# Gelu, query, key and value products as five one-pass float32r products of exact high and low parts

**Profiler page.** One profiled execution on the slowest core, in us unless ns is written; L12 is line 12 of the kernel. 1 busy time (PEld: TensorE's weight loads), 2 busy tenths in 40 slices (PEclk: granted clock), 3 DMA queues, 4 the chain that ended last, 5 costly groups with the idle time before them and its releaser, 6 DMA issues. The chain is left out here.

```text
span 1944.2 us, 40411 instructions
## 1 busy us (share of the span) xinstructions
PE 1772.3 (91%) x11436; PEld 1197.1 (62%) x11436; DVE 1229.9 (63%) x3493; ACT 1014.0 (52%) x2406; POOL 395.2 (20%) x642
## 2 busy tenths in 40 slices
PE   5799999999999999999999986779999999999995
PEld 4566666666667667667666743346666566666663
DVE  3266776776766767777787664337776566665662
ACT  1245455455454555555545553346656566666662
POOL 6202131131131121221213111112211111211120
PEclk9799999999999999999999987799999999999997
DMA  4212222222232231232222223124443344443431
GB/s 160 60 29 67 78 70 55 73 78 58 62 86 50 64 95 46 69 88 51 72 78 71 62 82 95 32 70 109 110 125 103 97 111 111 107 126 100 113 98 44
DMA packets 170006, 158.23 MB, mean 81 GB/s; under 512 B 33692, under 2 KB 144168, under 8 KB 169768
## 3 DMA queue, kind: packets, MB, share of 16 engines
q1 hardware_dynamic: 159496, 135.39, 25.8%
q0 software_dynamic: 8960, 20.73, 4.8%
q10 hardware_dynamic: 1440, 0.75, 0.1%
HBM read 89.47 MB, written 58.12 MB: 76 GB/s over the span
## 5 line engine op out<-in xcount | busy, mean ns | idle before, releaser
L1018 ACT ACTIVATE prob<-sps 128x324 f32<-128x324 f32 (+1 forms) x1392 | 562.6, 441 | 373.7 <-PE sps L1440 293.8
L1287 DVE TENSOR_REDUCE mxh<-mps 108x1 f32<-108x324 f32 x1152 | 514.8, 487 | 243.3 <-PE mps L1480 239.5
L1480 PE MATMUL mps<-kpack,qpack 96*108 96x324 bf16 x1728 | 384.8, 292 | 29.2 <-PEq L138 11.0
L1440 PE MATMUL sps<-qpack,kpack 128*128 128x324 bf16 (+1 forms) x1344 | 367.4, 312 | 17.6 <-DMA qpack<-mT 6.7
L1480 PEld LDWEIGHTS mps<-kpack,qpack 96*108 96x108 bf16 x1728 | 212.6, 129 | 150.5 <-issue 45.9
L1461 PE MATMUL aps<-prob,v 128*32 128x324 f32 x2688 | 263.6, 458 | 1.7 <-issue 0.7
L1440 PEld LDWEIGHTS sps<-qpack,kpack 128*128 128x128 bf16 (+1 forms) x1344 | 144.7, 112 | 130.9 <-ACT prob L1018 69.0
L1419 PE MATMUL lin<-yT,w 128*128 128x324 f32 x576 | 185.4, 453 | 11.8 <-ACT g L917 9.8
L830 POOL DMA_DIRECT2D att_d<-av x128 | 68.4, 539 | 538.2 <-ACT av L1032 535.8
L1287 DVE TENSOR_REDUCE mxs<-mps 108x2 f32<-108x392 f32 x288 | 160.5, 557 | 15.3 <-PE mps L1480 12.3
L1419 PEld LDWEIGHTS lin<-yT,w 128*128 128x128 f32 x576 | 102.7, 192 | 58.7 <-issue 28.1
(11 more groups left out here) (161 smaller groups left out, 2487.0 us busy)
## 6 DMA issues: line engine op xcount, KB each, us to landing
qpack<-scr_q SPq DMA_DIRECT2D x96, 243.0 KB, 3.3
kpack<-scr_k SPq DMA_DIRECT2D x96, 121.5 KB, 3.4
scr_q<-piece SPq DMA_DIRECT2D x32, 243.0 KB, 2.9
scr_k<-piece SPq DMA_DIRECT2D x32, 243.0 KB, 3.4
kpack<-scr_k SPq DMA_DIRECT2D x96, 81.0 KB, 3.2
att_d<-av POOLq DMA_DIRECT2D x128, 60.8 KB, 2.4
bc<-rec_d SPq DMA_DIRECT2D x96, 81.0 KB
scr_q<-piece SPq DMA_DIRECT2D x32, 162.0 KB, 3.0
```

Of the source, the lines that this page charges most:

```text
L1018: nc.scalar.activation(prob[0:rows, slot, :], sps[0:rows, n % 2, 0:N], ACT.Exp, scale=SCALE).then_inc(att.exped.sem, 1)
L1287: nc.vector.tensor_reduce(dst, src, AX.X, ALU.max, negate=True).then_inc(att.mps.free["dve"].sem, 1)
L1440: mm(sps[0:rows, n % 2, 0:N], kpack[:, 4 * q + hd, k * att.rows:k * att.rows + rows], qpack[:, 4 * q + hd, :], start=True, stop=True).then ...
L1480: done = mm(bank[0:P, s * SC:s * SC + k1 - k0], qpack[0:6 * D, 4 * q + hd, t * P:(t + 1) * P], kpack[0:6 * D, 4 * q + hd, k0:k1], start=Tr ...
```

**Old kernel.**

| | us |
|---|---|
| time, median of 3 runs (lowest to highest) | 1952.45 (1947.51 to 1953.31) |
| profiled execution: its time / span of the profile | 1945.84 / 1944.2 |
| busy: TensorE (PE) / VectorE (DVE) / ScalarE (ACT) / GpSimd (POOL) | 1772.3 (91%) / 1229.9 (63%) / 1014.0 (52%) / 395.2 (20%) |
| first loop, 600 to 900 us: PE / DVE / ACT busy, granted clock | 286.19 / 214.24 / 159.86, 0.99 |
| change of loops, 1150 to 1250 us: PE / DVE / ACT busy, granted clock | 71.44 / 44.11 / 37.84, 0.84 |
| second loop, 1400 to 1700 us: PE / DVE / ACT busy, granted clock | 288.43 / 192.98 / 186.34, 0.99 |

**Task.**

```
h = h + _L0_ffn_ref(_layernorm(h))      # gelu(xt @ in_weight.T + in_bias) @ out_weight, 192 -> 768 -> 192
h = h + _L1_attn_ref(_layernorm(h))     # qkv = xt @ W_qkv, xt = tokens and 196 shared ones; 12 heads of 16
h = h + _L1_ffn_ref(_layernorm(h))      # below
...
xg = jnp.einsum('becn,bnd->becd', dispatch, y) * in_mask
h = jnp.einsum('becd,fd->becf', xg, w1) + b1
h = jnp.einsum('becn,becf->bnf', dispatch, h)     # 192 -> 768 + 3 * 192
x_mlp, x_qkv = (h[..., :MLP_HID], h[..., MLP_HID:])
x_attn = softmax(q k / 4) v;  x_mlp = gelu(x_mlp)
```

**Patch.** Weights and operands of these products are kept as two parts of type float32r: the high part is a copy to that type, the low part is what the copy left. Channels 0 to 127 form the first chunk; the second chunk holds the high parts of channels 128 to 191 in its upper 64 rows and their low parts in the lower 64, against doubled weights. A step is then five float32r products in place of two float32 ones. In the first loop ScalarE copies the high part out of the transpose and VectorE subtracts it for the low part. In the second loop VectorE multiplies, ScalarE copies the high part three times, VectorE subtracts twice, and SyncE fetches a row of counts, which the bias is multiplied by, after the value product. GpSimd splits the weights at the start; those of the second loop go to DRAM and come back over the first loop's weights by ScalarE's queue at the change of loops. The five counts' transfers of a batch become one. The products of the shared tokens at the start use the same parts as float32.

```diff
+        w_all = sb("w_all", [KP, 2, 2, FH + 3 * C], fp32r)
...
+        xT2 = sb("xT2", [KP, 3, N], fp32r)
+        xS = sb("xS", [KP, 3, NX], fp32r)
...
+        yT = sb("yT", [KP, 4, N], fp32r)
...
@@ -698,8 +718,8 @@
                     sp.dma_start(y_d[j], yA[:, :, :]).then_inc(spilled.sem, 16)
 
             def counts(j):
-                for k, a, b, e in ((0, 0, 24, 0), (0, 24, 48, 1), (0, 48, 96, 2), (1, 0, 96, 3), (1, 96, 97, 0)):
-                    sp.dma_start(cntb[a:b, k, :], cnt_d[j, e].partition_broadcast(b - a)).then_inc(moe_in.sem, 16)
+                sp.dma_start(cntb[:, :, :], cnt_d[j].rearrange("g (a k) n -> g a (k n)", a=1).broadcast_to([16, 8, 2 * N])
...
+                elif name == "scale" and k == 1:
+                    moe.filled(sp, i, "v_1")
+                    sp.dma_start(yT[0:HALFWAY, 3, :].bitcast(fp32), cnt_d[j, 0, 0].partition_broadcast(HALFWAY)).then_inc(cnt_in.sem, 16)
...
+            def first_weights():
+
+                pool.wait_ge(raw_in.sem, 48)
+                copy, minus = nc.gpsimd.tensor_copy, nc.gpsimd.tensor_tensor
+                step(copy(w_all[:, 0, :, FH:], raw_qkv))
+                step(minus(w_all[:, 1, :, FH:], raw_qkv, w_all[:, 0, :, FH:], ALU.subtract))
+                step(copy(xT2[:, 0, 0:SC], raw_sc[:, 0, :]))
+                step(copy(xT2[:, 2, 0:SC], raw_sc[:, 1, :]))
+                step(minus(xT2[:, 1, 0:SC], raw_sc[:, 0, :], xT2[:, 0, 0:SC], ALU.subtract))
+                step(minus(xT2[0:HALFWAY, 2, 0:SC], raw_sc[0:HALFWAY, 1, :], xT2[0:HALFWAY, 2, 0:SC], ALU.subtract))
+                copy(xS[:, :, N:NX], xT2[:, :, 0:NX - N]).then_inc(w_split.sem, 1)
...
+            def second_weights(part):
+
+                copy, minus = nc.gpsimd.tensor_copy, nc.gpsimd.tensor_tensor
+                cols = slice(W1C * part, W1C * (part + 1))
+                pool.wait_ge(raw_1in.sem, 16 + 16 * part)
+                pool.wait_ge(w_1out.sem, 32 * part)
+                step(copy(hi_1, raw_1[:, 0:2, :]))
+                step(minus(lo_1[:, 0, :], raw_1[:, 0, :], hi_1[:, 0, :], ALU.subtract))
+                step(minus(lo_1[HALFWAY:, 1, :], raw_1[HALFWAY:, 1, :], hi_1[HALFWAY:, 1, :], ALU.subtract))
+                step(copy(lo_1[0:HALFWAY, 1, :], raw_1[0:HALFWAY, 2, :]))
+                step(minus(lo_1[32:HALFWAY, 1, :], raw_1[32:HALFWAY, 2, :], lo_1[32:HALFWAY, 1, :], ALU.subtract))
+                pool.dma_start(w_1d[:, 0, :, cols], hi_1.bitcast(fp32)).then_inc(w_1out.sem, 16)
+                pool.dma_start(w_1d[:, 1, :, cols], lo_1.bitcast(fp32)).then_inc(w_1out.sem, 16)
...
+            def prob_ready():
+
+                second_weights(1)
+                pool.wait_ge(w_1out.sem, 64)
...
+            def tops_of(ring, i, what, n, dst, k, j):
+
+                ring.filled(act, i, what)
+                nc.scalar.copy(dst[CHUNK[k], 2 * k, 0:N], ring.at(i, what)[CHUNK[k], 0:N]).then_inc(tops[n].sem, 1)
...
+            def second_weights(c0, c1, done=w_1in):
+
+                act.dma_start(w_all[:, :, :, c0:c1].bitcast(fp32), w_1d[:, :, :, c0:c1]).then_inc(done.sem, 16)
+
+            def second_begins():
+
+                front.filled(act, B - 2, f"hid{FT - 1}")
+                front.filled(act, B - 2, "qk2")
+                act.wait_ge(w_1out.sem, 64)
+                second_weights(FH, FH + 2 * C)
+                second_weights(0, FH)
...
+                if att is one and k == 1 and isinstance(j, int) and j == B - 1:
+                    second_weights(FH + 2 * C, FH + 3 * C, w_1v)
...
+                elif name == "scale":
+                    act.wait_ge(scaled.sem, scaled.at(j, k + 1))
+                    nc.scalar.copy(yT[CHUNK[k], 2 * k, :], yB[CHUNK[k], k, :]).then_inc(y_tops.sem, 1)
+                    if k == 1:
+                        nc.scalar.copy(yT[HALFWAY:, 3, :], yB[HALFWAY:, 1, :]).then_inc(y_tops.sem, 1)
...
+            def rest_of(ring, i, what, n, dst, k, j):
+
+                ring.filled(dve, i, what)
+                dve.wait_ge(tops[n].sem, tops[n].at(j, k + 1))
+                out = dst[0:HALFWAY, 2, 0:N] if k else dst[:, 1, 0:N]
+                nc.vector.tensor_tensor(out, ring.at(i, what)[CHUNK[k], 0:N], dst[CHUNK[k], 2 * k, 0:N],
                                         ALU.subtract).then_inc(ring.free["dve"].sem, 1)
...
-                    dve.wait_ge(moe_in.sem, moe_in.at(j, 96))
+                    dve.wait_ge(moe_in.sem, moe_in.at(j, 32))
                     moe.filled(dve, i, "v_1")
-                    nc.vector.tensor_tensor(yT[:, k, :], yB[:, k, :], cntb[:, k, :], ALU.mult).then_inc(yT_ready.sem, 1)
+                    nc.vector.tensor_tensor(yB[CHUNK[k], k, :], yB[CHUNK[k], k, :], cntb[CHUNK[k], k, :], ALU.mult).then_inc(scaled.sem, 1)
+                    for m in range(2 * k):
+                        out = yT[0:HALFWAY, 2, :] if m else yT[:, 1, :]
+                        dve.wait_ge(y_tops.sem, y_tops.at(j, m + 1))
+                        nc.vector.tensor_tensor(out, yB[CHUNK[m], m, :], yT[CHUNK[m], 2 * m, :], ALU.subtract).then_inc(yT_ready.sem, 1)
...
+            def products(w, x, last):
+
+                return ((w[:, 0, 0], x[:, 0]), (w[:, 1, 0], x[:, 0]), (w[:, 0, 0], x[:, 1]), (w[:, 0, 1], x[:, 2]), (w[:, 1, 1], x[:, last]))
...
+            def wide_transposes(ring, i, what, k, src):
+
+                b = ring.bank(pe, i, what)
+                for t in range(T):
+                    done = nc.tensor.transpose(b[:, t * P:(t + 1) * P], src[:, t, HALFWAY * k:HALFWAY * k + 128], ident[0:P, 0:P])
+                done.then_inc(ring.full.sem, 1)
...
+            def tokens_split(ring, i, what, t, x, c0, rows, fifth, last):
+
+                b = ring.bank(pe, i, what) if t % 2 == 0 else ring.at(i, what)
+                for n, (w, x) in enumerate(products(w_all, x, fifth)):
+                    done = mm(tiles2(b)[0:rows, t % 2, :], x[:, t * rows:(t + 1) * rows], w[:, c0:c0 + C], start=n == 0, stop=n == 4)
+                if last:
+                    done.then_inc(ring.full.sem, 1)
...
+            def channels_split(ring, i, what, c, x, fifth):
+
+                b = ring.bank(pe, i, what)
+                for n, (w, x) in enumerate(products(w_all, x, fifth)):
+                    done = mm(b[:, 0:N], w[:, c:c + 128], x[:, 0:N], start=n == 0, stop=n == 4)
                 done.then_inc(ring.full.sem, 1)
...
-                    by_channel(front, i, what, k, xT2, w_in, 0, 128)
+                    if k == 0 and isinstance(i, int) and i == -1:
+                        pe.wait_ge(in_split.sem, 2)
+                    channels_split(front, i, what, 128 * k, xT2, 2)
...
-                    by_token(front, i, what, 2 * k + c, *pair(xS, w_qkv, 2 * C), TK1, last)
+                    tokens_split(front, i, what, 2 * k + c, xS, FH + 2 * C, TK1, 2, last)
...
+            def scaled_in(j, signal_in, n):
+
+                pe.wait_ge(yT_ready.sem, yT_ready.at(j, 2))
+                pe.wait_ge(y_tops.sem, y_tops.at(j, 3))
+                pe.wait_ge(cnt_in.sem, cnt_in.at(j, 16))
+                if comes_first(two, j):
+                    pe.wait_ge(signal_in.sem, n)
...
-                    pe.wait_ge(yT_ready.sem, yT_ready.at(j, 2))
-                    by_channel(moe, i, what, k, yT, w_1, FH, 128)
+                    scaled_in(j, w_1in, 32)
+                    channels_split(moe, i, what, FH + 128 * k, yT, 3)
                 elif name == "hid":
-                    pe.wait_ge(yT_ready.sem, yT_ready.at(j, 2))
-                    by_channel(moe, i, what, k, yT, w_1, 0, 128)
+                    scaled_in(j, w_1in, 32)
+                    channels_split(moe, i, what, 128 * k, yT, 3)
                 elif name == "v":
-                    pe.wait_ge(yT_ready.sem, yT_ready.at(j, 2))
-                    by_token(moe, i, what, 2 * k + c, *pair(yT, w_1, FH + 2 * C), P, last)
+                    scaled_in(j, w_1v, 16)
+                    tokens_split(moe, i, what, 2 * k + c, yT, FH + 2 * C, P, 3, last)
...
+    def doubled(w):
+
+        return _np.stack([w[0:128], _np.concatenate([w[128:], w[128:]])], 1)
```

More of the change, by code:

```diff
@@ L31 @@
 NP = 12
+NX = 384
+CHUNK = (slice(0, 128), slice(64, 128))
 NK1P = (KT1 - 1) * TK1 + 32
@@ L72 @@
          "tload": 0, "hold": -1, "yload": 2, "scale": 1, "qk": 1, "hid": 1, "todram": 1, "pack0": 1, "pack1": 1}
-BY_DVE = ("zt", "inv", "proj", "out", "proj4", "log", "prt", "fin", "qk")
-BY_ACT = ("tok", "t1", "zv", "val", "dft", "t2", "hid", "t3", "v", "t4", "t5")
+BY_DVE = ("t2", "t3", "zt", "inv", "proj", "out", "proj4", "log", "prt", "fin", "qk")
+BY_ACT = ("tok", "t1", "zv", "val", "dft", "hid", "v", "t4", "t5")
 def has(i, lo, hi):
@@ L277, in build @@
 def build(nc, A):
-    fp32, bf16, i32 = mybir.dt.float32, mybir.dt.bfloat16, mybir.dt.int32
+    fp32, fp32r, bf16 = mybir.dt.float32, mybir.dt.float32r, mybir.dt.bfloat16
     ALU, ACT, AX = mybir.AluOpType, mybir.ActivationFunctionType, mybir.AxisListType
@@ L525, in build @@
         ln1_done = signal("ln1_done")
```

(120 more changed lines are left out.)

42 lines of the change are left out of this document (22 added, 20 removed).

**Estimate beforehand.** The prediction took TensorE to bound both loops: about 138 us off it, less 53 us given back, makes 85 us less. It forecast 1867 us, range 1825 to 1960.

**After the run.** Run time went up by 1.3%.

The changed kernel takes 1973.9 us, median of 4 runs (1969.97 to 1978.07), against 1949.98 us for the kernel before in the same runs: a ratio of 1.0128, 95% interval 1.0100 to 1.0155. It is slower by 1.3%. Its profiled execution spans 1976.3 us.

The account below looks back on a forecast made before the run.

Parts of the forecast that it names:

- TensorE bounds both loops: Both loops: TensorE, busy 286 and 288 of 300 us, sets the time, so work leaving it mostly leaves the time.
- the copies, subtractions and the fetch after the scaling: Second loop, between scaling and product: a ScalarE copy, VectorE subtraction and counts fetch add about 1.5 us x 16 = 24 us.
- The first loop's subtractions: First loop's transposes: an extra VectorE subtraction costs about 0.7 us x 16 = 11 us.
- The gain per product: Both loops: 0.43 us saved per step and 0.15 per value tile, about 138 us off TensorE.
- The start: Kernel start: GpSimd's splitting, 2.6 us per 1152 elements, delays the first batches by about 12 us.
- The clock: TensorE's granted clock: looser queues lower it, as in the change of loops, costing another 6 us.
- The rival that was named: One-pass products paced by 192 ns weight loads: gain about 23 us, below 53 given back; about 1982 us; slower 0.17.

**Why the prediction was wrong.**

**The step that failed: that TensorE bounds both loops because it is busy 286 of 300 us, "so what leaves TensorE there mostly leaves the time".** About 106 us of TensorE's work left (an estimate from the lengths of the products), and the kernel became 24 us slower. The busy share was misread. A lone score matmul is recorded as 0.30 us long while a second one behind it adds 0.14, so a TensorE that is held up for 0.1 to 0.2 us between products shows as busy.

The Trainium skill, page "Perfetto Trace Analysis", section "Identifying the Most-Contended Engine", says that matmul busy share is not a good measure of how close a kernel is to roofline (the best that the chip allows), because pipelined matmuls look smaller in the trace, and names the share of peak arithmetic and that of weight loads in its place. Here the share of weight loads was 62% over the span, and the runs agree that TensorE was not the limit; but these records err the other way, and a held-up matmul looks longer.

The plainest evidence is the changed kernel with no low parts made in either loop. All five products are done, the mean granted clock is that of the kernel before (0.959 and 0.957), and it took 1919.6 us, in one run: 29 us less than the kernel before, for about 106 us less work on TensorE. With the parts made but three of the five products done, some 100 us less work again, the kernel took 1964.7 us in place of 1973.9, with intervals that overlap. There the work turned into waits, and the clock fell: the second loop's granted clock was 0.99 before, 0.95 with five products and 0.91 with three.

**What sets the batches instead.** Engines go through one list in order with two or three banks between them, and chains through the other engines fix where the list goes on. One was shown in the first loop: the reciprocals of the denominators go to DRAM and back, 8.0 to 8.5 us in most batches before and after the change, and the six gelu steps lie in that time. With the subtractions for the low parts left out TensorE ended them early and waited 0.5 to 1.3 us for the normalisation in most batches. With the fetch of the reciprocals left out as well that wait was gone, the loop lost another 1 us per batch and the kernel 25 us (1958.0 to 1932.9). The chain that holds the second loop near 40 us a batch with no parts made was not isolated.

**The main cause of the loss: making the parts, above all in the second loop.** With the making left out in both loops and everything else kept, the kernel took 1919.6 us (one run) in place of 1973.9: it costs 54 us, against the 29 us that the lighter products gave. In the second loop the prediction gave the copies, subtractions and the fetch after the scaling 1.5 us per batch, 24 us in all, against a far larger gain. The size was nearly right: with that making alone left out the second loop took 563.2 us in place of 592.3, 29 us less, and the kernel 1941.9 us, faster than the kernel before. But there was little gain to set against it. TensorE waited 1.50 us at the scaling in each of the last 14 batches (0.29 to 0.37 us before), and the lower clock was granted for 51 us of the loop in place of 3. The copies need not fill ScalarE to do this: in the trace they stand in its list ahead of the exponentials that free the banks of scores. No run took the copies, the subtractions and the fetch apart.

**The first loop's subtractions**, put at 11 us, cost 16 (1973.9 to 1958.0 us without them). With them the first gelu product and the first query and key product each start about 0.85 us later behind ScalarE's first copy of their operand (2.45 in place of 1.61 us, and 1.96 in place of 1.11). Where the clock was full, a first-loop batch took about 69.0 us before the change and 69.7 after; that the loop as a whole became 12 us shorter was not foreseen and is luck of the clock. The lower level was granted for 7 us of it in place of 50, worth about 21 us at half the speed, against 14 x 0.7 = 10 us of longer batches (an estimate); why the clock rose there is not shown.

**The gain per product was over-sized.** A step was to save 0.43 us and saved 0.35 (two steps 2.45 us before, 1.75 after); a value tile 0.15, and it saved nothing in the first loop (0.81 us both times) and 0.1 in the second. That makes about 106 us and not 138, a fault of size beside the first one.

**The start** was put at 12 us and cost 7.5 (85.3 to 92.8 us up to the second batch). GpSimd's splitting of the weights holds the first batches in one more way than its length; timeline of the changed kernel:

```profile
86.13 1.29 POOL L845 CAST prob<-prob 128x1344 fp32r<-128x1344 f32 x1
86.19 4.70 DVE L1198 TENSOR_SCALAR xn<-hin,mean,root 108x192 f32<-108x192 f32 x3 [2.51 <-POOL root L893]
87.50 1.60 POOL L846 TENSOR_TENSOR prob<-prob 128x672 fp32r<-128x672 f32 x1
...
90.95 1.31 PE L1525 MATMUL lin<-ident,xn 108*96 108x108 f32 x6 [8.54 <-DVE xn L1198]
```

**The change of loops** was not in the sum and cost 15 us (275.2 to 290.4 us). Fetching the second loop's weights and storing the picks stand beside a wait of TensorE that grew from 4.5 to 11.1 us; with the fetch cut to 32 columns a piece that wait was 6.8 us, but the change of loops took 290.4 us all the same. With no low parts made in either loop it took 277.8 us, with that wait still at 9.8 us. So most of the 15 us goes with the making of the parts there; the path from one to the other is open.

**The clock** was given 6 us as loss. In the first loop it rose instead; in the second loop, and at the change of loops (96 us at the lower level in place of 65), it fell. The Trainium skill, page "TensorE: Matmul & The Clock Gate", section "HAM oscillation — how this bites in real kernels", tells of a kernel that waits for DMA between bursts of matmuls and begins the next burst at the lower clock, again and again in its loop. The trace has the same pattern behind a wait for ScalarE: after a 1.50 us wait at the scaling, five products took 1.21 us, where 1.02 is usual. The lower level was granted within 12 us of the scaling in 11 of the last 14 batches, and in none of them in the kernel before or with the second loop's making of parts left out.

**The rival that was named**, weight loads that set a pace of 0.19 us for every one-pass product, gave 1982 us. That is near the measured time by chance, as it is not what happened: ten products took 1.75 us, about 0.16 each.

**What to carry to other kernels.**

Before work is taken off the engine that looks busiest, ask of each stretch what would start earlier if that work were shorter; a cheap test is to leave some of the work out, and if the time hardly moves and the granted clock has not fallen with it, it was never the limit. Preparing operands for a faster product can cost more than the product saves where it enters in-order lists of engines that also free banks for others: weigh the wait it puts ahead of those, not its busy time. A wait opened on TensorE is paid twice when it also lowers the clock.

**What the runs showed that was not expected.**

At the start three normalisations of VectorE, 0.37 us each as a rule, took 4.70 us together (1.35, 1.76 and 1.76) while GpSimd cast and subtracted weights beside them; the trace shows the two at the same time, and no run took them apart. And the first loop was longer with fewer products, in one trace each: 973.8 us with all five products and 980.8 us with three, with 7 and 48 us at the lower clock. The kernel as a whole ran 9 us shorter with three.
